# Local attention and FFN layers: every engine's order of stages, the lags and the PSUM banks set anew

### Which function is being tuned?

```python
WINDOW, DEPTH, HEADS, DIM_HEAD = 32, 6, 16, 64
def attn_layer(x, Wqkv, qs, ksc, Wo):
    q, k, v = heads(x @ Wqkv)
    q, k = l2norm(q) * qs, l2norm(k) * ksc
    q = q * cos * scale + rotate_half(q) * sin * scale
    k = k * cos / scale + rotate_half(k) * sin / scale
    # each window of 32 queries sees its own and the window before it
    sim = einsum('bhwie,bhwje->bhwij', bq, bk2) * 8.0
    attn = softmax(where(mask, -inf, sim), -1)
    return merge(einsum('bhwij,bhwje->bhwie', attn, bv2)) @ Wo
def ffn_layer(x, g, bln, W1, b1, W2, b2):
    a, gate = split((layernorm(x) * g + bln) @ W1 + b1)
    return a * gelu(gate) @ W2 + b2
for i in range(DEPTH):
    x = attn_layer(shift_tokens(x), ...) + x
    x = ffn_layer(shift_tokens(x), ...) + x
```

### What does the change do?

The lists of `step` of all five engines are put in another order, some lags change by one, and the uses are dealt to the six shared banks anew. No instruction of a stage is added, removed or altered. On PE the first half of a tile's scores moves from the head of the list to its end (lag 2), with the second half near the head of the next list, and the first turned quarter of q/k moves to the end of the list (lag 1); the second half of `attend` and `ffn_up` go to the next list's head (lags 4 and 5). On DVE the sum of squares comes first and `masked` of the first quarter last. On ACT `scale_logits` of the fourth quarter stands between the first two exponentials. The uses `turn_logits0` and `turn_logits1` lie in one bank.

```diff
--- before.py
+++ after.py
@@ -1241,30 +1241,30 @@
         EMPTIED[f"turn_logits{j}"] = [(pt_made, 4, j + 1)]
 
     USES = [
-        ("scores0", 1, 3),
-        ("scores1", 5, 3),
-        ("ffn_down", 4, 6),
-        ("values1", 2, 2),
-        ("scores2", 1, 3),
-        ("scores3", 0, 3),
-        ("qk0", 3, 1),
-        ("qk1", 4, 1),
-        ("turn_logits0", 5, 3),
-        ("qk2", 1, 1),
+        ("values0", 0, 2),
+        ("attend1", 3, 4),
+        ("qk0", 1, 1),
+        ("scores2", 0, 3),
+        ("scores3", 5, 3),
+        ("turn_logits0", 2, 3),
+        ("ffn_down", 3, 6),
+        ("project", 0, 4),
+        ("qk1", 5, 1),
         ("turn_logits1", 2, 3),
-        ("project", 0, 4),
-        ("turn_logits2", 2, 3),
-        ("attend0", 5, 3),
-        ("turn_logits3", 3, 3),
-        ("turn_qk0", 0, 2),
-        ("turn_qk1", 2, 2),
-        ("dens", 4, 3),
-        ("qk3", 3, 1),
-        ("attend1", 0, 3),
-        ("values0", 1, 1),
-        ("turn_qk2", 4, 2),
+        ("turn_logits2", 3, 3),
+        ("turn_logits3", 0, 3),
+        ("turn_qk1", 4, 2),
+        ("qk2", 2, 1),
+        ("dens", 3, 3),
+        ("attend0", 0, 3),
+        ("turn_qk2", 1, 2),
+        ("qk3", 4, 1),
         ("turn_qk3", 5, 2),
-        ("turn_x", 2, 0)]
+        ("values1", 3, 2),
+        ("turn_x", 0, 0),
+        ("scores0", 5, 2),
+        ("scores1", 2, 2),
+        ("turn_qk0", 1, 1)]
     BANK = {use: bank[b] for use, b, _ in USES}
     S_GROUPS = [(0, 2, 4, 6), (1, 3, 5, 7), (8, 10, 12, 14), (9, 11, 13, 15)]
     NT = LAYERS * TILES
@@ -1396,19 +1396,19 @@
                 load_it(l)
 
             def step(n, p, i=None, l=None):
+                on(spread_dens, n, p, 4)
                 if i == 4:
                     reload(ff_done, 1, load_w1, l)
-                on(spread_dens, n, p, 4)
                 if i == 5:
                     reload(y2_done, 1, load_w2, l)
-                if i == 1:
-                    reload(v_done, 2, load_wv, l)
-                on(first_window, n, p, 2)
                 if i == 3:
                     reload(y_done, 1, load_wo, l)
                 on(pack_dens, n, p, 3)
                 if i == 0:
                     reload(qk_done, 4, load_wqk, l)
+                if i == 1:
+                    reload(v_done, 2, load_wv, l)
+                on(first_window, n, p, 2)
                 on(row_dens, n, p, 3)
 
             for n in range(PAIRS):
@@ -1521,10 +1521,10 @@
                 on(normalise, n, p, 4, 0)
                 on(normalise, n, p, 4, 1)
                 on(norms, n, p, 2)
+                on(pick_mask, n, p, 2)
+                on(k_prev, n, p, 2)
                 on(add_b2, n, p, 4)
-                on(pick_mask, n, p, 1)
                 on(ln_rstd, n, p, 4)
-                on(k_prev, n, p, 2)
                 on(rope_sum, n, p, 1, 0)
 
             in_steps(pool, step)
@@ -1635,29 +1635,29 @@
                                    bias=b1_col[0:w, bass.ds(n // PAIRS, 1), 1, ch]).then_inc(gelu_made, 1)
 
             def step(n, p):
+                on(evac_q, n, p, 2, 0)
+                on(evac_o, n, p, 4, 1)
+                on(evac_v, n, p, 2, 0)
                 on(gelu, n, p, 5)
                 on(scale_logits, n, p, 3, 1)
-                on(evac_v, n, p, 2, 1)
                 on(square, n, p, 1, 0)
-                on(square, n, p, 1, 1)
                 on(exps, n, p, 3, 0)
+                on(scale_logits, n, p, 3, 3)
                 on(exps, n, p, 3, 1)
-                on(scale_logits, n, p, 3, 3)
-                on(square, n, p, 1, 2)
                 on(exps, n, p, 3, 2)
                 on(exps, n, p, 3, 3)
                 on(ffn_in, n, p, 4)
-                on(evac_q, n, p, 2, 0)
+                on(square, n, p, 1, 1)
                 on(evac_dens, n, p, 3)
+                on(evac_q, n, p, 2, 1)
+                on(square, n, p, 1, 2)
+                on(evac_k, n, p, 2, 0)
                 on(evac_o, n, p, 3, 0)
-                on(evac_q, n, p, 2, 1)
                 on(square, n, p, 1, 3)
-                on(evac_o, n, p, 3, 1)
+                on(evac_k, n, p, 2, 1)
+                on(evac_v, n, p, 2, 1)
+                on(attn_in, n, p, 0)
                 on(evac_z, n, p, 4)
-                on(evac_v, n, p, 1, 0)
-                on(evac_k, n, p, 2, 0)
-                on(evac_k, n, p, 2, 1)
-                on(attn_in, n, p, 0)
 
             in_steps(act, step)
 
@@ -1779,26 +1779,26 @@
                                   ALU.add).then_inc(xa_written, 1)
 
             def step(n, p):
-                on(masked, n, p, 2, 0)
+                on(sumsq, n, p, 1)
                 on(masked, n, p, 2, 1)
-                on(ffn_out, n, p, 5)
+                on(scale_logits, n, p, 2, 0)
                 on(neg_max, n, p, 2, 0)
-                on(scale_logits, n, p, 2, 0)
                 on(masked, n, p, 2, 2)
                 on(masked, n, p, 2, 3)
+                on(ffn_out, n, p, 5)
+                on(neg_max, n, p, 2, 1)
                 on(scale_logits, n, p, 2, 2)
-                on(neg_max, n, p, 2, 1)
+                on(residual, n, p, 3)
+                on(gate, n, p, 4)
                 on(rope, n, p, 0, 0)
-                on(gate, n, p, 4)
-                on(residual, n, p, 3)
+                on(k_norm, n, p, 1)
+                on(ln_stats, n, p, 3)
                 on(rope, n, p, 0, 1)
                 on(rope, n, p, 0, 2)
-                on(ln_stats, n, p, 3)
-                on(k_norm, n, p, 1)
+                on(inv_den, n, p, 2)
                 on(ln_apply, n, p, 3)
-                on(inv_den, n, p, 2)
                 on(rope, n, p, 0, 3)
-                on(sumsq, n, p, 0)
+                on(masked, n, p, 1, 0)
 
             in_steps(dve, step)
             dve.wait_ge(xa_written, TILES + 2 * NB)
@@ -1955,32 +1955,32 @@
                 e.then_inc(y2_done, 1)
 
             def step(n, p):
-                on(scores, n, p, 3, n, p, 0)
+                on(values, n, p, 2, n, p, 0)
+                on(attend, n, p, 4, n, p, 1)
+                on(ffn_up, n, p, 5, n, p)
+                on(qk, n, p, 1, n, p, 0)
+                on(scores, n, p, 3, n, p, 1)
+                on(turn_logits, n, p, 3, n, p, 0)
                 on(ffn_down, n, p, 6, n, p)
-                on(values, n, p, 2, n, p, 1)
-                on(scores, n, p, 3, n, p, 1)
-                on(qk, n, p, 1, n, p, 0)
+                on(project, n, p, 4, n, p)
                 on(qk, n, p, 1, n, p, 1)
-                on(turn_logits, n, p, 3, n, p, 0)
+                on(turn_logits, n, p, 3, n, p, 1)
+                on(turn_logits, n, p, 3, n, p, 2)
+                on(turn_logits, n, p, 3, n, p, 3)
+                on(turn_qk, n, p, 2, n, p, 1)
+                on(turn_xm, n, p, 4, n, p)
                 on(qk, n, p, 1, n, p, 2)
-                on(turn_logits, n, p, 3, n, p, 1)
-                on(project, n, p, 4, n, p)
-                on(turn_logits, n, p, 3, n, p, 2)
-                on(attend, n, p, 3, n, p, 0)
-                on(turn_logits, n, p, 3, n, p, 3)
-                on(turn_xm, n, p, 4, n, p)
-                on(turn_qk, n, p, 2, n, p, 0)
-                on(turn_qk, n, p, 2, n, p, 1)
                 on(dens, n, p, 3, n, p)
                 on(turn_back, n, p, 4, n, p)
+                on(attend, n, p, 3, n, p, 0)
+                on(turn_qk, n, p, 2, n, p, 2)
                 on(qk, n, p, 1, n, p, 3)
-                on(attend, n, p, 3, n, p, 1)
-                on(values, n, p, 1, n, p, 0)
+                on(turn_qk, n, p, 2, n, p, 3)
+                on(values, n, p, 2, n, p, 1)
+                on(turn_x, n, p, 0, n, p)
+                on(scores, n, p, 2, n, p, 0)
                 on(turn_z, n, p, 4, n, p)
-                on(turn_qk, n, p, 2, n, p, 2)
-                on(turn_qk, n, p, 2, n, p, 3)
-                on(turn_x, n, p, 0, n, p)
-                on(ffn_up, n, p, 4, n, p)
+                on(turn_qk, n, p, 1, n, p, 0)
 
             in_steps(pe, step)
```

### What did one profiled run look like?

One profiled execution on the slowest core, in us unless ns is written; L12 is line 12 of the kernel. 1 busy time (PEld: TensorE's weight loads), 2 busy tenths in 40 slices (PEclk: granted clock), 3 DMA queues, 4 the chain that ended last, 5 costly groups with the idle time before them and its releaser, 6 DMA issues.

```text
span 5500.0 us, 167167 instructions
## 1 busy us (share of the span) xinstructions
PE 5017.4 (91%) x53828; PEld 3567.6 (65%) x53828; DVE 4044.2 (74%) x14381; ACT 3709.9 (67%) x8147; POOL 3503.0 (64%) x2645
## 2 busy tenths in 40 slices
PE   8999987775899999999999999999999999999997
PEld 5667765554666666666666666666666666666665
DVE  6722223333888888888888888888888888888886
ACT  2234431111788888888888888888888888888886
POOL 5500001112777787878887778778787778788875
PEclk9999996665999999999999999999999999999998
DMA  1010000001111121111111112111121111211111
GB/s 39 1 31 0 0 9 0 0 0 38 34 39 37 35 52 43 39 37 39 48 47 37 39 37 50 45 39 37 36 52 42 41 35 41 50 45 37 39 35 47
DMA packets 165565, 186.03 MB, mean 34 GB/s; under 512 B 82450, under 2 KB 97820, under 8 KB 164348
## 3 DMA queue, kind: packets, MB, share of 16 engines
q1 hardware_dynamic: 165500, 185.20, 13.8%
HBM read 129.69 MB, written 3.67 MB: 24 GB/s over the span
## 4 chain that ended last, share of the span: by engine, by line
PE 39%; DVE 22%; issue 8%; POOL 4%; DVEq 1%; POOLq 0%; ACT 0%; DMA 0%; SPq 0%; ACTq 0%
DVE logits L1734 6%; DVE logits L1717 6%; PE bank L1826 5%; PE bank L1944 5%; PE bank L1843 5%; PE bank L1906 4%; PE bank L1862 3%; PE bank L1917 3%; PE bank L1891 3%; PE bank L1875 3%; PE bank L1832 3%; POOL ln_var_eps L1513 2%; DVE qk_roped L1685 2%; DVE rope_sin_part L1686 2%; DVE rope_sin_part L1687 2%
## 5 line engine op out<-in xcount | busy, mean ns | idle before, releaser
L1480 POOL TENSOR_TENSOR inv_norm<-sumsq_clamped,neg_half 128x32 f32<-128x32 f32 x192 | 1050.1, 5470 | 23.4 <-POOL sumsq_clamped L1477 15.2
L1471 POOL TENSOR_TENSOR qk_roped<-qk_roped,rope_sin_part 128x1024 f32<-128x1024 f32 x384 | 907.0, 2362 | 7.6 <-DVE rope_sin_part L1687 7.6
L1826 PE MATMUL bank<-wqk,x_shift_T 128*128 128x512 f32 x1536 | 793.9, 619 | 16.0 <-ACT x_shift_T L1544 1.1
L1604 ACT ACTIVATE logits<-logits,neg_max,q_logit_scale 128x128 f32<-128x128 f32 x1536 | 631.4, 485 | 215.7 <-DVE neg_max L1726 215.7
L1734 DVE TENSOR_SCALAR logits<-logits,row_max,q_logit_scale 128x128 f32<-128x128 f32 x1536 | 757.2, 553 | 0.0
L1499 POOL TENSOR_TENSOR attn_out_T<-attn_out_T,inv_denoms 128x512 f32<-128x512 f32 x384 | 483.6, 1280 | 202.4 <-DMA inv_denoms<-row_scratch 200.5
L1875 PEld LDWEIGHTS bank<-identity,logits 128*128 128x128 f32 x3072 | 353.9, 142 | 377.8 <-issue 357.7
L1875 PE MATMUL bank<-identity,logits 128*128 128x128 f32 x3072 | 481.4, 280 | 127.6 <-DVE logits L1734 125.9
L1612 ACT ACTIVATE weights_T<-bank 128x512 f32<-128x512 f32 x768 | 442.0, 595 | 175.1 <-PE bank L1875 172.8
L1685 DVE TENSOR_TENSOR qk_roped<-bank,rope_tab 128x512 f32<-128x512 f32 x768 | 509.2, 663 | 8.6 <-ACT squares L1561 8.6
L1513 POOL TENSOR_SCALAR ln_var_eps<-ln_mean_var 128x1 f32<-128x1 f32 x192 | 145.7, 759 | 569.0 <-DVE ln_mean_var L1758 568.3
(11 more groups left out here) (248 smaller groups left out, 12387.4 us busy)
## 6 DMA issues: line engine op xcount, KB each, us to landing
inv_denoms<-row_scratch SPq DMA_DIRECT2D x384, 256.0 KB, 4.0
v_first_window<-v SPq DMA_DIRECT2D x383, 128.0 KB, 2.4
wqk<-in_L_ffn_Wqkv SPq DMA_DIRECT2D x6, 1024.0 KB
wv<-in_L_ffn_Wqkv SPq DMA_DIRECT2D x6, 512.0 KB
wo<-in_L_ffn_Wo SPq DMA_DIRECT2D x6, 512.0 KB, 4.0
denoms_packed<-denoms_rows SPq DMA_DIRECT2D x192, 8.0 KB
row_scratch<-inv_denoms_packed SPq DMA_DIRECT2D x192, 8.0 KB, 1.4
out<-layer_x SPq DMA_DIRECT2D x4, 512.0 KB, 4.4
```

Source lines behind the costliest of these rows:

```text
L1471: pool.tensor_tensor(t1[:, par, part], t1[:, par, part], t2[:, part], ALU.add).then_inc(u_made, 1)
L1480: pool.tensor_tensor(rn[:, par, :], ssc[:, par, :], neg_half[:, :], ALU.pow).then_inc(rn_made, 1)
L1604: e = act.activation(Sm[:, par, h, :], Sm[:, par, h, :], ACT.Identity, bias=nb[:, par, h:h + 1], scale=rq8[:, par, h:h + 1])
L1826: pe.matmul(BANK[f"qk{j}"][:, :], xsT[:, par, :], wqk[:, j * 512:(j + 1) * 512], start=True, stop=True).then_inc(qk_done, 1)
```

### How long did it take before?

| what | value |
|---|---|
| time before, median of 3 runs | 5518.66 us (5517.65 to 5520.72) |
| time of the profiled execution | 5501.78 us |
| its span | 5500.0 us |
| PE busy over the span | 5017.4 us (91%) |
| DVE busy | 4044.2 us (74%) |
| ACT busy | 3709.9 us (67%) |
| POOL busy | 3503.0 us (64%) |
| PE busy in 3000 to 4000 us, all within the six layers | 948.89 us |
| granted TensorE clock in 3000 to 4000 us, share of full speed | 1.00 |
| tiles' sums of squares (one for each tile step) in 3000 to 4000 us | 47 |

### Did it help?

Run time went up by 4.6%.

The changed kernel takes 5770.51 us (median; 5762.98 to 5777.69) against 5518.15 us before: ratio 1.0459, 95% interval [1.0441, 1.0477]. It is slower by 252 us, 1.3 us for each of the 192 tile steps.

A forecast was written before the change was run, and what follows sets the result against it. The prediction took PE to bound the six layers, busy 949 of 1000 us. A wait of 0.87 us a step saved, less 0.6 us returned, nets 0.27 us, 52 us in all: 5465 us, between 5375 and 5590 us.

The forecast's parts named there:

- What bounds the kernel: PE bounds the six layers, busy 949 of 1000 us; its work stays, so only waits can go.
- The wait that was to go: PE's turn of the first scaled logits waits for VectorE's scaling; at most 0.87 us a step, 167 us, to be saved.
- What was to come back: PE's second logit turn waits for the first exponential, the fourth for ScalarE's row; about 0.6 us a step lost.
- The two terms: Before PE's logit turns: 0.87 us a step saved, about 0.6 us returned; net 0.27 us a step, 52 us.
- The way to the other side: VectorE's scaling meets GpSimd's normalisation every step: 0.4 us a step beyond today, about 5600 us; chance of slower 0.38.

### Why was the prediction wrong?

The forecast was 5465 us (5375 to 5590), a gain of 52 us; measured were 5770.51 us, a loss of 252 us against 5518.15 us.

**The main cause.** In the changed kernel the second half of the values, and so the copy of v, stands at the end of the step, and the DMA queue issues its list in order, with the two copies of v for a tile's first window ahead of the row of inverse softmax denominators. The row is ready and waits 2.4 us behind copies that wait for v (2.2 to 2.8 us in all steps from 2000 to 4000 us; 0.2 us at most in the kernel before). That ties the denominators of one tile to the values of another and closes a loop of 22.5 us: normalisation, inverse norms (5.47 us), k's scaling, rope, last turn of k, values, copy of v, queue, row, spread, next normalisation. With the row put ahead of these copies and nothing else touched, the changed kernel took 5505.64 us, 265 us less and 0.9973 [0.9957, 0.9989] of the kernel before. With the reciprocal moved 1.3 us earlier on VectorE instead, it took 5772.32 us: the data was earlier, the queue was not.

**What bounds the kernel.** The prediction said PE, priced the waits before the turns of the logits, and in its sum put every other wait of the new order at nothing. This is the step that failed. PE bounded the kernel before, whose chain of waits lay on PE for 39%; after, PE has 6% of the chain, and GpSimd (26%), issue (15%), DVE (12%) and DMA (11%) most of the rest. On PE the loop shows as waits that had no term: the wait for the normalisation before the projection rose from 5.2 to 241.9 us in the whole run, PE's idle time before the turns of q and k from 1.7 to 156.9 us. The prediction followed PE's list and the lists that feed it within a step, and gave no term to the DMA queue's list, though the diff reorders that too. The trace before held a sign, no more: GpSimd waited 200.5 us for the spread denominators, 46.4 us of it in 3000 to 4000 us in 38 of about 47 steps, so that in four steps of five they came after GpSimd was ready for them, though PE did not yet pay for it.

**The wait that was to go.** The turn of the first scaled logits was to lose its wait of 0.67 to 1.07 us. It did: PE's idle time before the turns of the logits fell from 127.6 to 6.4 us in the whole run. But it was worth less than the 167 us put on it, which are the mean of two steps times 192 steps: the page before has 127.6 us, 0.66 us a step.

**What was to come back.** Two turns of logits that share a bank, and ScalarE's row of table load, exponential and scaling, were to return 0.6 us a step to PE. In the changed kernel this is hidden behind the loop. With the row put ahead it shows: PE waits 0.39 and 0.38 us, 0.77 us a step. The mechanism was right and the estimate a little small. The two terms cancel: PE's idle time before the turns of the logits is 143.5 us in that kernel, against 127.6 us before the change. So all that the new lists gain there is 0.3%, 5505.64 us beside 5514.53 us for the kernel before, 9 us instead of the 52 that were forecast.

**The way to the other side.** The strongest rival was a collision of the first scaling of the logits with GpSimd's normalisation. This one didn't happen: in the changed kernel the first scaling takes 1.11 us, and all scalings on VectorE together fell from 757.2 to 618.2 us. (Before, it hit not about half of the steps, as the prediction took it, but most: the first scaling took over 1.3 us in 83 of 94 from 2000 to 4000 us.) In the changed kernel the normalisation meets the third quarter's scaling instead, which takes 2.21 us. That did not set the time: PE hardly waits before the turns of the logits (6.4 us in the whole run), and VectorE, done with that scaling, still waits 2.50 us for the inverse norms in the step read. With the row put ahead, no scaling is hit in most steps (437.7 us for all). The price named for it, 5600 us, lay nearer to the result than the forecast, for a wrong reason.

**What the new lists share in the loss.** The queue's new list put alone into the kernel before cost 2.5% (5661.87 us), through another wait: the first-window copies were late, and ScalarE could not write v again. The queue's old list put alone into the changed kernel gave 6459.36 us in a single run, at a lower granted clock (0.92 against 1.00). So the loss belongs to the pair of queue list and engine lists. That the late copy of v is needed for it is read from the chain; a kernel with the new lists and an early copy of v was not tried.

### What carries over to other kernels?

A list that is issued in order couples whatever stands in it, data or no data: read the DMA queue's timeline beside the engines', and ask of every entry what the one behind it must wait for. When lists are reordered, follow a tile's work around until it comes back to the same entry one tile later; the longest such loop is a floor for the step, however much each engine idles. An edit that opens one loop can close a longer one: moving the inverse norms ahead of the normalisation removed the DMA wait and cost another 8.6% of the changed kernel's time (6268.10 against 5770.51 us), part of it by the clock.

### What did the runs show of the hardware?

The clock of TensorE followed PE's waits. In the changed kernel with the inverse norms put ahead of the normalisations, PE stood for 3.28 us before the projection, and the stretches of 2 us around it show the following (length us, busy us of PE, PEld, DVE, ACT, POOL with counts, granted clock, DMA share, GB/s):

```profile
3626.00:3628.00 2.00, 0.39 (x4) 0.19 (x2) 2.00 (x15) 1.98 (x5) 2.00 (x1) 1.00 0.00 0
3628.00:3630.00 2.00, 0.33 (x1) 0.36 (x2) 0.38 (x2) 1.99 (x4) 2.00 (x3) 0.77 0.00 0
3630.00:3632.00 2.00, 2.00 (x11) 2.00 (x11) 0.00 (x0) 0.94 (x3) 0.74 (x1) 0.50 0.00 0
3632.00:3634.00 2.00, 2.00 (x12) 1.47 (x12) 0.63 (x3) 0.00 (x0) 0.23 (x1) 0.88 0.00 0
```

After two stretches in which PE was busy for 0.39 and 0.33 us the granted clock is 0.50, the lower of its two levels (1.2 GHz), and the projection that follows takes 3.36 us. In the changed kernel, which waits there too, but for 2.15 us in the step read, the clock stays at 1.00 and the projection takes 2.29 us. The Trainium skill, in "TensorE: Matmul & The Clock Gate", section "What's actually happening", has two states, 1.2 and 2.4 GHz, of which the lower follows idleness; the stretches at 0.50 and 1.00 agree, and the values between are read here as stretches that hold both. So the wait of PE before the projection was paid for twice, and part of that run's excess (mean clock 0.91 from 2000 to 4000 us, against 1.00 in the changed kernel) is the clock's; how large a part was not measured.
